# Moving loads to ScalarE's queue, and re-spacing the slots of a gated cross-attention block

## What was changed

Ten loads (the rest of x and ctx, eight pieces of W1 and W2) are issued by ScalarE inside its slot loop instead of by SyncE. The mask's load is cut in two. The value projection of pair 0 is done ahead of the slot loop, and its mask later. The row chain has two slots between its steps for pairs 2 and 3, and a table of its own for pair 1. The gate product is one slot behind its up step; up, `h_turn` and `down` are later. For the entries from B-4 on the steps get new slots; the last entry's tanh and gate product use a buffer of their own (the space of W1 as loaded).

```diff
-        PE_ENTRY = {"shift0": -3, "shift1": 1, "att": 10, "back": 12, "y_turn": 17, "up0": 19, "up1": 21,
-                    "h_turn": 27, "down": 30}
-        DVE_ENTRY = {"nm0": 3 - AHEAD, "nm1": 7 - AHEAD, "att": 10, "back": 12, "y_max": 14, "silu0": 19, "silu1": 21,
-                     "h_max0": 22, "h_max1": 23, "down": 30}
-        POOL_ENTRY = {"y": 12, "y_quant": 14, "h_quant": 23}
-        PE_LATE = {B - 3: {"up1": 20, "h_turn": 23, "down": 24},
-                   B - 2: {"back": 11, "y_turn": 13, "up0": 14, "up1": 15, "h_turn": 18, "down": 20},
-                   B - 1: {"back": 11, "y_turn": 13, "up0": 14, "up1": 14, "h_turn": 16, "down": 17}}
-        DVE_LATE = {B - 3: {"silu1": 20, "h_max0": 20, "h_max1": 21, "down": 24},
-                    B - 2: {"back": 11, "y": 11, "y_max": 11, "y_quant": 11, "silu0": 14, "silu1": 15, "h_max0": 15, "h_max1": 16,
-                            "down": 20},
-                    B - 1: {"back": 11, "y": 11, "y_max": 11, "y_quant": 11, "silu0": 14, "silu1": 14, "h_max0": 15, "h_max1": 15,
-                            "h_quant": 15, "down": 17}}
-        POOL_LATE = {B - 3: {"h_quant": 21}, B - 2: {"rstd": 11, "h_quant": 16}, B - 1: {"rstd": 11}}
+        PE_ENTRY = {"shift0": -3, "shift1": 1, "att": 10, "back": 12, "y_turn": 17, "up0": 21, "up1": 23, "h_turn": 30, "down": 35}
+        DVE_ENTRY = {"nm0": 3 - AHEAD, "nm1": 7 - AHEAD, "att": 10, "back": 12, "y_max": 14, "silu0": 22, "silu1": 24,
+                     "h_max0": 23, "h_max1": 25, "down": 35}
+        POOL_ENTRY = {"y": 12, "y_quant": 14, "h_quant": 25}
+        PE_LATE = {B - 4: {"h_turn": 27, "down": 28},
+                   B - 3: {"up1": 22, "h_turn": 24, "down": 25},
+                   B - 2: {"up0": 19, "up1": 19, "h_turn": 23, "down": 24},
+                   B - 1: {"back": 11, "y_turn": 13, "up0": 14, "up1": 14, "h_turn": 17, "down": 18}}
+        DVE_LATE = {B - 4: {"down": 28},
+                    B - 3: {"silu0": 21, "silu1": 22, "h_max0": 22, "h_max1": 22, "down": 25},
+                    B - 2: {"y": 12, "y_max": 12, "y_quant": 12, "silu0": 20, "silu1": 21, "h_max0": 21, "h_max1": 21, "down": 24},
+                    B - 1: {"back": 11, "y": 12, "y_max": 12, "y_quant": 12, "silu0": 14, "silu1": 14, "h_max0": 15, "h_max1": 15,
+                            "h_quant": 15, "down": 18}}
+        POOL_LATE = {B - 3: {"h_quant": 22}, B - 2: {"rstd": 12, "h_quant": 21}, B - 1: {"rstd": 11}}
         Y_ON_DVE, H_ON_DVE = (B - 2, B - 1), (B - 1,)
 
         STEPS = ("shift0", "shift1", "nm0", "nm1", "att", "back", "rstd", "y", "y_max", "y_quant", "y_turn", "up0", "up1", "silu0", "silu1",
@@ -175,41 +180,47 @@
             return [{w: at[w] for w in STEPS if w in at} for at in steps]
 
         PE_AT, DVE_AT, POOL_AT = by_entry(PE_ENTRY, PE_LATE), by_entry(DVE_ENTRY, DVE_LATE), by_entry(POOL_ENTRY, POOL_LATE)
-        PE_PAIR = {"k": -10, "q": -9}
-        DVE_PAIR = {"stats": -12}
-        ACT_PAIR = {"k": -10, "q": -9, "hi_k": -9, "hi_q": -8, "mid_k": -8, "mid_q": -7}
-        POOL_PAIR = {"xn": -12, "mask_k": -10, "mask_q": -9, "rest_k": -9, "rest_q": -8, "low_k": -8, "low_q": -7}
-        ROWS_AT = -8
+        PE_PAIR = {"k": -14, "q": -13}
+        DVE_PAIR = {"stats": -16}
+        ACT_PAIR = {"k": -14, "q": -13, "hi_k": -12, "hi_q": -11, "mid_k": -10, "mid_q": -9}
+        POOL_PAIR = {"xn": -15, "mask_k": -14, "mask_q": -13, "rest_k": -12, "rest_q": -11, "low_k": -10, "low_q": -9}
+        PE_FIRST = {"k": -12, "q": -8}
+        DVE_FIRST = {"stats": -12}
+        ACT_FIRST = {"k": -12, "q": -8, "hi_k": -9, "hi_q": -7, "mid_k": -8, "mid_q": -6}
+        POOL_FIRST = {"mask_k": -12, "xn": -11, "mask_q": -8, "rest_k": -9, "rest_q": -7, "low_k": -8, "low_q": -6}
+        ROWS_FIRST, ROWS_AT = -7, -10
         V_AT = -7
+        MASK_V_AT = -2
         X_REST_AT, WEIGHTS_AT = 1, 3
         W_AT = {"w_sum1": 8, "w_sum2": 12, "w_total": 13, "w_round1": 14, "w_round2": 15, "w_clip1": 15, "w_clip2": 16,
                 "w_turn1": 17, "w_turn2": 20}
         W_DVE = {"w_total": 13}
-        LAST = U * (B - 1) + 18
+        LAST = U * (B - 1) + 19
...
-            return [(w, p) for p in range(1, PAIRS) for w, at in table.items() if s == max(2 * U * p - AHEAD + at, 1 - AHEAD)]
+            return [(w, p) for p in range(1, PAIRS) for w, at in (first if p == 1 else table).items() if s == 2 * U * p - AHEAD + at]
...
@@ SyncE's loop @@
-            load_mask(2, B, S["ld_mask_rest"])
+            load_mask(4, B, S["ld_mask_rest"])
...
-                    at = s - (2 * U * p - AHEAD + ROWS_AT)
+                    at = s - (2 * U * p - AHEAD + (ROWS_FIRST if p == 1 else ROWS_AT))
...
-                if 0 <= s - WEIGHTS_AT < 2 * PIECES:
-                    load_weights(s - WEIGHTS_AT)
-                if s == X_REST_AT:
-                    sp.dma_start(x_sb[:, 4:B, :], x[4:B].rearrange("b c t -> c b t")).then_inc(S["ld_x_rest"], 16)
-                if s == X_REST_AT + 1:
-                    sp.dma_start(c_sb[:, 4:B, :], ctx_in[4:B].rearrange("b c t -> c b t")).then_inc(ld_c[4], 16)
...
@@ ScalarE's loop, after the exponential and the copies of the slot @@
+                if 0 <= s - WEIGHTS_AT < 2 * PIECES:
+                    load_weights(s - WEIGHTS_AT)
+                if s == X_REST_AT:
+                    act.dma_start(x_sb[:, 4:B, :], x[4:B].rearrange("b c t -> c b t")).then_inc(S["ld_x_rest"], 16)
+                if s == X_REST_AT + 1:
+                    act.dma_start(c_sb[:, 4:B, :], ctx_in[4:B].rearrange("b c t -> c b t")).then_inc(ld_c[4], 16)
...
-                        if i >= 1:
+                        if 1 <= i < B - 1:
                             act.wait_ge(S["hq_ready"], i)
-                        nc.scalar.activation(hb[:, o:o + 512], ps_max[:, n % VEC, :], ACT.Tanh,
+                        nc.scalar.activation(hb_of(i)[:, o:o + 512], ps_max[:, n % VEC, :], ACT.Tanh,
                                              scale=ys[:, i, 3:4]).then_inc(S["tanh_done"], 1)
...
@@ VectorE, ahead of its loop @@
+            dve.wait_ge(S["v_clear"], 1)
+            dve.wait_ge(S["first_v"], 1)
+            dve.wait_ge(S["ld_bv"], 16)
+            set_bias_v(0, exp_bank[0]).then_inc(S["v_bias"], 1)
...
@@ TensorE, ahead of its loop @@
+            pe.wait_ge(S["w_turned"], 3)
+            project("v", 0, exp_bank[0]).then_inc(S["first_v"], 1)
```

More of the change, by code:

```diff
@@ L114, in gated_block @@
         gate_mean = sb("gate_mean", [128, 1], F32)
+        hb = sb("hb", [128, FF], F32)
         w1T = sb("w1T", [128, DC, FF], BF16)
@@ L118, in gated_block, with hb_of @@
         w_q = [sb(f"w{w + 1}_q", [128, WN // 128], F16) for w in range(2)]
+        hb_last = w_nat[0][:, 0:FF]
+        def hb_of(b):
+            return hb_last if b == B - 1 else hb[:]
         stats2 = sb("stats2", [128, 6], F32)
@@ L127, in gated_block @@
         ys = sb("ys", [128, B, 4], F32)
-        hb = sb("hb", [128, FF], F32)
         hs = sb("hs", [128, B, 6], F32)
@@ L131, in gated_block @@
         hT = sb("hT", [128, FF], BF16)
-        names = """ld_x0 ld_x1 ld_x2 ld_x_rest ld_mask0 ld_mask_rest ld_mrow0 ld_mrow ld_mflat ld_wq ld_wk ld_wv ld_bias ld_bv ld_gates ld_w1 ld_w2
+        names = """ld_x0 ld_x1 ld_x2 ld_x_rest ld_mask0 ld_mask1 ld_mask_rest ld_mrow0 ld_mrow ld_mflat ld_wq ld_wk ld_wv ld_bias ld_bv ld_gates ld_w1 ld_w2
             eye eye16 consts dve_consts nm_clear aug_set0 aug_set tg_ready
             turned_w w_turned bias_row bias_ready mask_turned mask_ready positions
-            ln_stats rstd_ready xn_ready first_k first_q first_qk first_hi first_rest first_mid first_low
+            ln_stats rstd_ready xn_ready first_k first_q first_qk first_hi first_rest first_mid first_low first_v v_bias
             entry0_rows shift_turned shift_out y_turned y_out
@@ L141, in gated_block @@
             nm_ready shift0_in shift_in pv_done pv_copied
-            ln2_stats y_ready y_max y_scale yq_ready h_max h_scale hq_ready h_half h_half_out rstd2_ready stored
+            ln2_stats y_ready y_max y_scale yq_ready h_max h_scale hq_ready h_half h_half_out rstd2_ready h_last_scale stored
             w_sum w_tot w_scaled w_rounded w_quant w_copied silu_done dve pool""".split()
@@ L187, in gated_block, with of_pair @@
         W_DVE = {"w_total": 13}
-        LAST = U * (B - 1) + 18
+        LAST = U * (B - 1) + 19
         def of_entry(table, s):
             return [(w, b) for b in range(B) for w, at in table[b].items() if s == U * b + at]
-        def of_pair(table, s):
-            return [(w, p) for p in range(1, PAIRS) for w, at in table.items() if s == max(2 * U * p - AHEAD + at, 1 - AHEAD)]
+        def of_pair(table, first, s):
+            return [(w, p) for p in range(1, PAIRS) for w, at in (first if p == 1 else table).items() if s == 2 * U * p - AHEAD + at]
         def of_weights(s, table=W_AT):
@@ L199, in of_v @@
         def of_v(s):
```

(69 more changed lines are left out.)

## The program it belongs to

```python
# B=8 entries, 128 channels, T=256 columns; 16 heads of 8; FF=1024. All f32.
x = x + tanh(g_xattn) * xattn(layernorm(x), ctx, mask, mask, Wq, bq, Wk, bk, Wv, bv)
x = x + tanh(g_ffn)  * ffn(layernorm(x), W1, W2)
# xattn, per entry and head: q = Wq t + bq, k = Wk s + bk, v = Wv s + bv
#   dot  = mask * (q^T k) / sqrt(8) - (1 - mask) * 1e6
#   out  = (softmax(dot) * mask) v
# ffn: bitlinear(silu(bitlinear(x, W1)), W2)
#   bitlinear(x, w) = act_quant(x) @ weight_quant(w)^T
#   act_quant: 127 / max|row|, rounded; weight_quant: 1 / mean|w|, rounded to -1, 0, 1
```

## Where the time went without the edit

| what | value |
|---|---|
| time, median of 3 runs | 234.63 us (234.62 to 235.0) |
| the profiled execution | 235.7 us; span 233.8 us; granted TensorE clock 0.869 |
| busy: TensorE / VectorE / ScalarE / GpSimd | 153.6 / 155.0 / 118.5 / 90.4 us |
| stretch 60 to 80 us, VectorE busy | 16.04 us of 20 |
| 200 to 215 us, VectorE busy | 7.83 us of 15, clock 0.89 |
| 215 to 234 us, VectorE busy | 7.90 us of 19, clock 0.56 |

### Its profile

How to read it: one execution, slowest core, us unless ns; L and a number is a source line. 1 busy time by engine, 2 the same in 40 slices (tenths; PEclk the granted TensorE clock), 3 DMA queues, 4 the chain that set the end, 5 groups by cost and what they waited for, 6 DMA issues and landing times.

```text
span 233.8 us, 4088 instructions
## 1 busy us (share of the span) xinstructions
PE 153.6 (66%) x1394; PEld 70.7 (30%) x1403; DVE 155.0 (66%) x357; ACT 118.5 (51%) x169; POOL 90.4 (39%) x168
## 2 busy tenths in 40 slices
PE   2624596509867778696693787867986879375424
PEld 1211332205422533342333223522342343223202
DVE  5758958706887765986792479968867931715571
ACT  1330059506589978546547545465566545550221
POOL 4369448000149852531388323602612340144100
PEclk9999999956979997997996779998899976989555
DMA  5277484995307160100350702000000000000000
GB/s 174 64 149 175 122 194 92 274 229 135 97 3 91 32 188 16 45 7 0 42 75 25 202 4 70 3 3 3 27 3 0 28 3 3 0 24 22 12 12 22
DMA packets 18936, 15.61 MB, mean 67 GB/s; under 512 B 2226, under 2 KB 18628, under 8 KB 18916
## 3 DMA queue, kind: packets, MB, share of 16 engines
q1 hardware_dynamic: 17000, 14.42, 26.8%
q10 hardware_dynamic: 1916, 0.94, 1.4%
HBM read 5.65 MB, written 1.05 MB: 29 GB/s over the span
## 4 chain that ended last, share of the span: by engine, by line
PE 33%; DVE 21%; issue 14%; ACT 10%; SPq 9%; DMA 7%; POOL 5%; ACTq 0%; POOLq 0%; DVEq 0%
DVE nmx L807 9%; PE ps_pv L1067 8%; SPq L282 5%; DMA w_nat<-in_L_ffn_W 5%; ACT hb L678 4%; PE ps_max L1116 3%; PE ps_max L1038 3%; DVE hb L893 3%; PE ps_exp L1046 3%; PE ps_max L1078 3%; PE ps_exp L1129 2%; PE ps_max L1145 2%; PE ps_max L983 2%; DVE hs L898 2%; DMA wqkv<-in_L_xattn_Wq 1%
## 5 line engine op out<-in xcount | busy, mean ns | idle before, releaser
L807 DVE TENSOR_REDUCE nmx<-ps_max 128x2 f32<-128x512 f32 x128 | 82.0, 684 | 21.5 <-PE ps_max L1038 21.0
L636 ACT ACTIVATE probs<-ps_exp 128x1024 f32<-128x1024 f32 x64 | 64.8, 1016 | 36.1 <-PE ps_exp L1046 35.6
L1067 PE MATMUL ps_pv<-probs,v_aug 128*32 128x256 f32 x512 | 45.9, 435 | 2.9 <-ACT yT L670 1.0
L1038 PE MATMUL ps_max<-rows 64*128 64x256 bf16 x256 | 28.6, 304 | 14.0 <-DVE nmx L807 10.3
L1046 PE MATMUL ps_exp<-rows 64*128 64x256 bf16 x256 | 27.8, 300 | 9.3 <-DMA rows<-negm 8.4
L893 DVE SCALAR_TENSOR_TENSOR hb<-hb,ps_max 128x512 f32<-128x512 f32 x16 | 11.0, 686 | 29.2 <-ACT hb L678 29.2
L375 POOL TENSOR_SCALAR rstd<-mv 128x1 f32<-128x1 f32 (+1 forms) x13 | 3.1, 242 | 64.8 <-DVE mv L855 51.4
L1038 PEld LDWEIGHTS ps_max<-rows 64*128 64x128 bf16 x256 | 12.3, 103 | 23.5 <-DVE nmx L807 14.5
L1046 PEld LDWEIGHTS ps_exp<-rows 64*128 64x128 bf16 x256 | 7.6, 97 | 35.7 <-issue 17.0
L1067 PEld LDWEIGHTS ps_pv<-probs,v_aug 128*32 128x32 f32 x512 | 10.9, 114 | 21.1 <-issue 16.9
L1145 PE MATMUL ps_max<-w2T,hT 128*128 128x256 bf16 x64 | 10.5, 319 | 7.4 <-DVE hb L893 4.4
(11 more groups left out here) (138 smaller groups left out, 234.7 us busy)
## 6 DMA issues: line engine op xcount, KB each, us to landing
rows<-parts SPq DMA_DIRECT2D x36, 128.0 KB, 2.4
w_nat<-in_L_ffn_W SPq DMA_DIRECT2D x8, 256.0 KB, 6.7
rows<-parts SPq DMA_DIRECT2D x18, 64.0 KB, 2.0
out<-x_sb SPq DMA_DIRECT2D x8, 128.0 KB, 1.7
mask_b<-in_mask_Bx1x_fk SPq DMA_DIRECT2D x1, 768.0 KB, 4.8
rows<-aug_m SPq DMA_DIRECT2D x6, 128.0 KB, 4.8
rows<-aug_s SPq DMA_DIRECT2D x6, 128.0 KB, 5.0
x_sb<-in_x SPq DMA_DIRECT2D x1, 512.0 KB, 5.8
```

The costliest lines, as they stand in the source:

```text
L636: nc.scalar.activation(probs[:, s % PROBS, :], ps_exp[:, exp_at[("exp", s)] % 2, :], ACT.Exp).then_inc(S["exp_done"], 1)
L807: nc.vector.tensor_reduce(nmx[:, b % 2, :, u // UQ * U + hh * UQ + u % UQ], ps_max[:, at % VEC, :].rearrange("t (c s) -> t c s", c=DC), AX ...
L1038: ins = nc.tensor.matmul(bank[:, c * T:(c + 1) * T], at_rows(0, b, h)[:, c * 128:(c + 1) * 128], at_rows(1, b, h), start=True, stop=True)
L1067: ins = nc.tensor.matmul(ps_pv[32 * j:32 * j + 32, 0:T], v_aug[:, b // 2 % 2, v0:v0 + 32], probs[:, g % PROBS, o:o + T], start=(half == 0 ...
```

## Timing with the edit

Change in run time: -5.0%.

| | before | after |
|---|---|---|
| time, median | 234.81 us (234.62 to 240.59) | 223.61 us (221.83 to 226.19) |
| ratio, 95% interval | | 0.950 [0.941, 0.959] |
| profiled execution; its span | 235.7; 233.8 us | 224.46; 222.5 us |
| granted clock of TensorE, mean | 0.869 | 0.885 |
| busy: TensorE / VectorE / ScalarE / GpSimd | 153.6 / 155.0 / 118.5 / 90.4 | 156.1 / 158.6 / 118.7 / 90.6 us |

What follows compares the result with a forecast made beforehand. VectorE, busy 155.0 of 233.8 us, was taken to bound the slots, the rest being steps that hold an engine in order; 3 + 3 + 3 + 3 = 12 us gained gave 222.6 us, range 214 to 230 us.

Steps and rivals of the forecast that it cites:

- The wait for tanh: VectorE waits 29.2 us for tanh before gate products; one slot more removes most, part turning into other waits: 3 us.
- The loads off SyncE: Slot 8's exponential waits 8.76 us for its shift; ten loads off SyncE let it issue earlier: 5 us, net 3 us.
- The 2 us that I took back for ScalarE's issuing: Taken off the 5 us at slot 8, since ScalarE now issues the loads between exponentials, about 0.6 us each.
- The row chain of pair 3: GpSimd reaches pair 3's mask product only at 122.97 us; two slots between steps should give back 3 us.
- The last entries: Last entry's `back` at 216.52 us, moved, is no longer held by the previous entry's quantisation: 4 us, less 1 us.

## Afterwards

### Why the prediction was right, and where its terms were not

The forecast was 222.6 us (214 to 230), as a sum of four gains of 3 us each; 223.61 us was measured, ratio 0.950 [0.941, 0.959]. The time was right and its split was not: the moved feed-forward steps alone are worth the whole gain, and beside them no other part of the change adds anything that the runs show.

**The main cause** is that the feed-forward steps of entries 0 to 4 no longer fall into the slots in which the turned h of the entry before and the back step of the entry after stand. With these slots alone in the kernel before, it took 220.94 us (ratio 0.944 [0.936, 0.952]); with them undone and all the rest of the change kept, 233.09 us (0.996 [0.989, 1.003]). From the exponential of slot 16 to that of slot 58 it took 114.7 us before, 98.5 us after, 97.7 us in the first of these and 110.3 us in the second. VectorE's work there was the same before and after (85.8 and 85.7 us); its idle time fell by 16.1 us. Before, ten gate products waited 16.1 us for the tanh there. At entry 3, ScalarE took the copy of the turned h of the entry before ahead of the tanh, VectorE stood 2.16 us before the gate product, and TensorE 1.93 us before the back step of the next entry, whose bank that product frees.

**The wait for tanh** (29.2 us before the gate products, 3 us counted): the right wait, and its gain was much too small. I took one slot of lag as the means, and held that the wait would partly turn into others. The lag alone (gate product one slot later, down one slot later for it) did just that: 231.75 us, ratio 0.987 [0.977, 0.998], with five back steps of TensorE still waiting 9.8 us in all for the gate product. The error was not to see that up and turn move to other slots, which takes away the cause of the wait. With that done the lag adds little: taken back in the changed kernel, slots 16 to 58 took 99.6 us for 98.5. That kernel took 226.41 us, but 2.3 us of its longer span lie ahead of slot 16, where its steps are those of the changed kernel.

**The loads off SyncE** (slot 8's shift issued earlier, 5 us, and 3 us net): nothing was left of it by slot 10. The shift for slot 8 was issued at 43.2 for 46.0 us and slot 8 came 4.0 us earlier, as I said; but slot 10 came at 59.5 for 58.9 us. The next wait stood behind the first: ScalarE waited 2.81 us for the first weights, and TensorE stood 3.66 us, to 55.2 us, before the scores of slot 16, which by the program need the rows of pair 1. It stood there also in the three other kernels with the loads on ScalarE in which slot 8 came by 51.6 us (1.7 to 2.1 us), and in all four it went on at 54.0 to 55.5 us. The earlier issue did not fix the landing either: with the feed-forward steps undone the same shift was issued at 43.3 us and slot 8 came at 53.9 us. I stopped the sum at the wait that ended, and did not look for the one behind it. The Trainium skill, on the page DMA: Bandwidth & Descriptors, section Issuing engines are not separate DMA queues, says that DMAs issued by different engines run on the same 16 DMA engines, and that several issuers save only issue time; the trace agrees, with the DMA engines busy 9 tenths in the slice of 44.5 to 50.1 us, as in the slice of 46.8 to 52.6 us before. The 2 us that I took back for ScalarE's issuing were not to be seen in the rows (below). Loads alone were not run; the kernel with only the feed-forward slots, which lacks them, was as fast as the changed one. With the row chain of pairs 2 and 3 put back, slot 16 came at 72.6 us, where it came at 76.1 us in the changed kernel and at 74.9 us before. So the loads may give some 2 us that the wider chain, whose first steps stand in the slots from 9 on, takes again; that is one profile and not shown.

**The row chain of pair 3** (two slots between its steps, 3 us): right in place, but no gain on top of the moved feed-forward steps. With the chain of pairs 2 and 3 put back the kernel took 219.23 us, ratio 0.933 [0.921, 0.944], not slower than the changed one; slots 32 to 34 took 6.0 us in place of 4.4, and the slots where the chain begins took less (slots 10 to 34 together 59.0 us, and 58.4 in the changed kernel). In the kernel before slots 32 to 34 took 8.4 us; with the feed-forward slots alone and the old chain they took 6.0 us, and with the whole change but the feed-forward slots 4.5 us. There slots 16 to 34 together took 4.3 us less than before. With the moved feed-forward slots alone these slots took 43.9 us, and with the whole change 41.8 us, so the two gains overlap, and the sum counted them as separate.

**The last entries** (the last `back` step no longer held by the quantisation before it, 3 us net): no gain, and in the profiles a loss. The last `back` came at 203.8 for 216.5 us, but measured from the last exponential it came 15.0 us later in place of 8.6 us, because the last sum over values stood behind the turn and down of entry 5. The part from slot 58 to the end took 47.9 us for 44.2 us. With the last three entries put back it took 43.2 us and the kernel 221.66 us (0.937 [0.924, 0.950]), which by the intervals is not told apart from the changed kernel. In all profiles, what follows the last exponential took 33.5 to 34.2 us with the new places and 25.9 to 28.0 us with the old ones; slots 58 to 63 gave back a part of that, and the whole part took 45.3 to 47.9 and 43.2 to 45.1 us. So the new places gained nothing, and the size of the loss is not shown.

So the sum was 16.2 gained in the slots, 1.2 lost ahead of them and 3.7 behind: 11.3 us, beside a forecast of 12. The 1.2 us are within what profiles of the same steps differ by. That the total came out is in good part luck: one gain was five times as large as its term, and three did not come on top of it.

What stays open: how much of the 16.2 us went through the clock. The granted clock of that stretch was 0.91 in the three kernels that were slow in it (before, lag alone, feed-forward slots undone), 0.97 after, and 1.00 with the feed-forward slots alone; TensorE was busy 85.8 us in it before and 79.8 us after. The waits of TensorE and the lower clock come and go together here, and no run separates them. One comparison gives a size: the changed kernel and the one with its last entries put back have the same steps up to slot 58, and took 98.5 us at 0.97 and 96.4 us at 1.00. Open too is which of the moved steps matters: up, gate product, turn and down were moved together. The lag of the gate product is not it, by the two runs above. Of the down step the trace of before shows that it stood one slot behind the next entry's second up step and waited for its bank, 4.4 us in four cases, so its new place can have a share.

### What to carry to other kernels

Where steps have fixed slots and engines run them in order, list for each slot, modulo the period, what every engine does of every entry in flight: a wait is cured by moving a step out of a slot in which an older entry's step stands ahead of it and a younger one needs its bank, more than by a slot of lag alone. Before counting a wait's end as gain, look what the same engine waits for next. Two changes that shorten the same stretch may not add up, so price one with the other in place. Steps put off out of the steady slots come back in the tail: here 33.5 us or more stood after the last exponential, in place of 28.0 us or less.

### What the runs showed of the hardware that was not expected

The ten loads that moved show 0.37 to 0.40 us each in ScalarE's queue, for 0.47 to 0.70 us on SyncE's, and the records stand beside ScalarE's compute: the issue at 44.69 us lies within the exponential of 44.68 us, which took 1.02 us, as others did without an issue beside them.

In the changed kernel TensorE stood 3.54 us ahead of 49.0 us. From 49.0 to 58.6 us, a stretch in which it stood another 3.66 us, its granted clock is 0.50, the lower level of 1.2 GHz, and from 58.6 to 66 us, after TensorE had been busy since 55.2 us, it is 1.00. Four matmuls for the row maxima take 0.64 us at 49.37 and 0.61 us at 55.21 us, and 0.38 us at 59.05 us, so an idle stretch is paid a second time in the work right after it.
